# Linear attention in row and column quarters of the array, in one run of steps, with its last tail put off

## The chip, the cores and the metric

The program runs on one core of one Trainium2 chip, as one launch. The metric is the time of one execution on the device in microseconds (us); less is better. TensorE (PE in the profile) multiplies from SBUF into PSUM, which here is eight banks of 128 x 512 fp32; VectorE (DVE) and ScalarE (ACT) read PSUM; GpSimd (POOL) works on SBUF only. TensorE's clock is granted at one of two levels, 1.2 and 2.4 GHz, and the profile gives the granted share (0.5 or 1.0).

## The reference, cut to what matters

The program is a decoder of twelve sublayers on `x` of 16 sequences of 128 tokens of 256 numbers, each ending in a residual and a layer norm. The change lies in the eleventh, a linear attention of `x` over a context of the same shape, with 16 heads of 16 numbers and 64 features per head:

```python
def _L3_xattn_ref(query, key, value, attention_mask, Wq, bq, Wk, bk, Wv, bv, Wqf, Wkf, Wo, bo):
    q = heads(query, Wq, bq, Sq)          # (b, 16, 128, 16)
    k = heads(key, Wk, bk, Sk)
    v = heads(value, Wv, bv, Sk)
    q_prime = jax.nn.relu(jnp.einsum('bhnd,fd->bhnf', q, Wqf))
    k_prime = jax.nn.relu(jnp.einsum('bhnd,fd->bhnf', k, Wkf))
    k_prime = k_prime * attention_mask[:, None, :, None]
    kv = jnp.einsum('bhnf,bhne->bhfe', k_prime, v)
    qkv = jnp.einsum('bhmf,bhfe->bhme', q_prime, kv)
    k_sum = jnp.sum(k_prime, axis=2)
    qk_sum = jnp.einsum('bhmf,bhf->bhm', q_prime, k_sum)[..., None]
    out = qkv / (qk_sum + 1e-08)
    return out.transpose(0, 2, 1, 3).reshape(B, Sq, H) @ Wo.T + bo
x = _layernorm(x + _L3_xattn_ref(x, ctx_2048, ctx_2048, mask_BxS2_ff1, ...))
```

## The kernel before

All sublayers share one scheme. `x` lies in SBUF by rows (`c.x`) and by columns (`c.xT`), the context by columns (`c.cxT`). The 16 sequences are four groups of four (`NG`, `GB`), 512 tokens each (`GT`). A sublayer is one block with an instruction list per engine, and between blocks stands a barrier of all engines. The next sublayer's weights are loaded by SyncE while one runs; those of the sublayer after the linear attention (`top4_moe`) are 10.5 MB. All data are fp32: one multiply in the code is two records in the trace, each with its own weight load.

The `Tail` of a group adds the residual to the output in banks 6 and 7 (`xs`), takes mean and variance (DVE), the reciprocal root (POOL), normalises (`xn`, DVE), stores the rows (POOL), and turns them into columns (eight transposes on PE, L353, two copies on ACT, L360 and L362). In the linear attention all of this comes at the end of each group (`tail.pe`, `tail.act`, `tail.dve`). Sublayers in `LATE_TAIL` instead run a group's tail inside the next group's work, and between two neighbours in that list (`tail.defer`, `tail.pending`) the last group's statistics, norm and transposes fall into the follower. `top4_moe` is in the list, `linear_attention` is not.

`linear_attention` (L2240) runs a loop over the four groups, and all per-sequence buffers but PSUM's are single. In a group:

- bias of the output: two multiplies of a row of ones (L2376) open banks 6 and 7;
- `query_features` (L2327): eight multiplies of 128x128 weights (block-diagonal `Wqf`, eight heads of 16 rows) with 512 columns of `qT`, into banks 0 and 1 by turns; ACT takes them out with the ReLU (L2421). Between them `values` (L2317 bias, L2320) and the copy by DVE (L2451);
- for each sequence: `key_features` (L2334, two multiplies of 512 columns into banks 2 and 3), which DVE takes out with ReLU and mask (L2458); `keys_values` (L2343, eight multiplies of 34 columns into bank 4), cut to the block's own heads by DVE (L2475); `outputs` (L2352, eight multiplies of 34 columns, weights from `qf`) into bank 5; DVE adds 1e-8, inverts 16 numbers a row and scales (L2465, L2466, L2468); `turn` (L2361) transposes the result, ACT copies it (L2425), and `out` (L2369) multiplies with `Wo` into banks 6 and 7;
- `project` (L2305) of the next group: 16 records of 512 columns into banks 0 to 3, taken out by ACT (L2414); then the group's tail.

PE takes its list in order, so what stands in it behind a waiting multiply waits too.

## Time and profile before

| what | us |
|---|---|
| median of three runs | 4761.51 (4760.37 to 4768.65) |
| the profiled execution, its own time | 4775.41 |
| its span, first to last instruction | 4773.7 |
| PE busy in the span | 3822.6 (80%) |
| DVE / ACT / POOL busy | 2689.7 / 1596.7 / 166.9 |
| granted TensorE clock, mean | 0.875 |
| linear attention, from its first multiply (3844.20) to that of the next sublayer (4134.00) | 289.8 |

The sublayers run one after another, so a change in one is read in the stretch of that one: its PE busy time, its clock, and what each engine waits for. A PE record's printed duration goes past the start of the next one (records overlap in the array); what a group of records costs is the distance from its first start to the next group's first start.

### The profile page before, as it was taken

Reading aid. Unit: us, or ns where it says so; the run is one execution under the profiler, and the core shown is the slowest. Engines: PE = TensorE matmul, PEld = TensorE weight load, DVE = VectorE, ACT = ScalarE, POOL = GpSimd, SP = SyncE. Lnnn points to the kernel's source line nnn. Section 1 sums busy time; section 2 is a strip of 40 time slices with the busy share of each in tenths; the row PEclk is TensorE's granted clock in tenths of the full one; section 3 lists DMA queues with packets and bytes.
Section 4 is the critical chain, followed back from the end, with each engine's and each line's share of the span. In section 5 each row is a group of like instructions: output and inputs, shape, how many; then the busy total and the mean of one; then the engine's idle time right before and its main releaser. Section 6 shows DMA issues by size and latency. Waiting matters only on the chain. (4 is left out here: it accounts for less than half of the span.)

```text
span 4773.7 us, 49541 instructions
## 1 busy us (share of the span) xinstructions
PE 3822.6 (80%) x15318; PEld 2371.0 (50%) x15334; DVE 2689.7 (56%) x5959; ACT 1596.7 (33%) x3986; POOL 166.9 (3%) x231
## 2 busy tenths in 40 slices
PE   6770766664998999989979976677668888899998
PEld 4440432222665666656655543344445545555555
DVE  4549358886776776767733346767535522223322
ACT  3331122233554545545511112256524411111111
POOL 0000000001000000000000000000000000000000
PEclk8875887776999999999989988778888878799999
DMA  1000010000000000000000000000000020000000
GB/s 51 0 0 20 8 71 0 0 0 35 1 1 2 1 1 1 1 1 36 15 26 1 0 18 0 0 21 0 1 24 0 0 93 0 0 0 1 0 1 18
DMA packets 9911, 53.91 MB, mean 11 GB/s; under 512 B 4180, under 2 KB 4581, under 8 KB 7272
## 3 DMA queue, kind: packets, MB, share of 16 engines
q1 hardware_dynamic: 9560, 49.23, 2.7%
q8 instruction: 108, 1.77, 0.2%
q10 hardware_dynamic: 144, 2.10, 0.1%
q14 instruction: 99, 0.81, 0.1%
HBM read 49.23 MB, written 2.10 MB: 11 GB/s over the span
## 5 line engine op out<-in xcount | busy, mean ns | idle before, releaser
L586 PE MATMUL bank<-x_cols,arena 128*128 128x512 f32 x1408 | 643.0, 600 | 17.4 <-DVE arena L677 13.5
L586 PEld LDWEIGHTS bank<-x_cols,arena 128*128 128x128 f32 x1408 | 268.5, 193 | 286.6 <-issue 262.3
L3052 PE MATMUL bank<-arena 128*128 128x512 f32 x768 | 367.8, 602 | 47.3 <-DVE arena L3356 26.9
L677 DVE TENSOR_TENSOR arena<-arena,bank 128x512 f32<-128x512 f32 x176 | 121.2, 689 | 497.6 <-PE bank L595 497.4
L639 ACT ACTIVATE arena<-bank 128x512 f32<-128x512 f32 x176 | 105.0, 598 | 780.2 <-PE bank L586 780.2
L616 PE MATMUL bank<-arena 128*128 128x256 f32 x1408 | 332.3, 378 | 0.0
L616 PEld LDWEIGHTS bank<-arena 128*128 128x128 f32 x1408 | 267.0, 190 | 90.4 <-issue 57.0
L1465 PE MATMUL bank<-arena,ident 128*128 128x512 f32 x256 | 170.8, 802 | 136.8 <-DVE arena L1615 136.7
L3121 PE MATMUL bank<-arena,xs 128*128 128x256 f32 x1024 | 248.7, 386 | 0.4 <-DVE xs L3326 0.3
L3224 ACT ACTIVATE arena<-bank,arena 128x128 f32<-128x128 f32 x512 | 181.3, 367 | 192.2 <-DVE arena L3386 192.2
L3062 PE MATMUL bank<-arena 128*128 128x512 f32 x384 | 203.1, 611 | 45.9 <-ACT arena L3213 35.3
L3121 PEld LDWEIGHTS bank<-arena,xs 128*128 128x128 f32 x1024 | 197.4, 193 | 80.5 <-issue 53.9
L3052 PEld LDWEIGHTS bank<-arena 128*128 128x128 f32 x768 | 138.0, 193 | 160.1 <-issue 157.0
L673 DVE TENSOR_TENSOR arena<-arena,bank 128x512 f32<-128x512 f32 x176 | 120.9, 687 | 164.8 <-PE bank L616 143.9
L3204 ACT ACTIVATE arena<-bank 128x512 f32<-128x512 f32 x192 | 114.9, 599 | 274.8 <-PE bank L3052 274.8
L3379 DVE SCALAR_TENSOR_TENSOR arena<-bank,arena 128x512 f32<-128x512 f32 x192 | 144.2, 751 | 110.6 <-ACT arena L3216 94.4
L353 PE MATMUL bank<-ident,xn 128*128 128x128 f32 x256 | 54.5, 384 | 149.0 <-DVE xn L330 149.0
L3089 PEld LDWEIGHTS bank<-arena 128*128 128x128 f32 x1024 | 133.3, 191 | 62.8 <-issue 62.8
L1465 PEld LDWEIGHTS bank<-arena,ident 128*128 128x128 f32 x256 | 53.0, 229 | 223.1 <-DVE arena L1615 203.8
L3213 ACT ACTIVATE arena<-bank,eps 128x512 f32<-128x512 f32 x192 | 133.5, 696 | 88.2 <-DVE arena L3381 69.4
L1536 ACT ACTIVATE arena<-arena 128x508 f32<-128x508 f32 x128 | 85.1, 712 | 216.6 <-DVE arena L1615 200.8
L1610 DVE TENSOR_TENSOR_SCAN arena<-arena 128x512 f32<-128x512 f32 x128 | 149.3, 1207 | 0.0
(433 smaller groups left out, 7180.5 us busy)
## 6 DMA issues: line engine op xcount, KB each, us to landing
arena<-in_L1x_wproj SPq DMA_DIRECT2D x1, 4096.0 KB, 11.9
arena<-in_L_wg SPq DMA_DIRECT2D x1, 3584.0 KB
arena<-in_L_wu SPq DMA_DIRECT2D x1, 3584.0 KB
arena<-in_L_wd SPq DMA_DIRECT2D x1, 3584.0 KB
arena<-in_L_w SPq DMA_DIRECT2D x3, 768.0 KB
arena<-in_ctx ACTq DMA_DIRECT2D x1, 2048.0 KB, 12.3
x_rows<-in_x SPq DMA_DIRECT2D x1, 2048.0 KB, 12.1
arena<-in_L_ffn_proj SPq DMA_DIRECT2D x2, 1024.0 KB
```

The lines of the kernel that those rows point to most:

```text
L586: last = nc.tensor.matmul(c.bank[bank + q % 2][:, :], weight[:, k, lo:lo + P], c.xT[:, k, g * GT:(g + 1) * GT], start=k == 0, stop=k == DC ...
L616: last = nc.tensor.matmul(tail.y_bank(i), h[:, q % 2, i * P:(i + 1) * P], wd[:, (j + first) % J, :], start=j == 0 and i % 2 == 0, stop=j = ...
L677: nc.vector.tensor_tensor(h[:, q % 2, :], au[:, q % 2, :], c.bank[4][:, :], ALU.mult)\
L1465: nc.tensor.matmul(c.bank[k][:, :], c.ident[:, :], hc[:, k, :], start=n == 1, stop=n == N, skip_group_check=True)\
L1610: ready[k] = link.mark(nc.vector.tensor_tensor_scan(h[:, k, :], da[:, k, :], dbu[:, k, :], 0.0, ALU.mult, ALU.add))
L3052: last = nc.tensor.matmul(c.bank[m % 2][:, :], w[:, k, :], src[:, k, :], start=k == 0, stop=k == DC - 1)
L3062: nc.tensor.matmul(c.bank[2][:, :], var128, sq[:, m % 2, :], start=True, stop=True)\
L3089: last = nc.tensor.matmul(c.bank[4 + m % 2][:, (2 * i + q) * P:(2 * i + q + 1) * P], heads[:, n % 2, q, tok], heads[:, n % 2, 2, tok], sta ...
L3121: last = nc.tensor.matmul(tail.y_bank(2 * h + i), cat[:, h, 2 * i + q, :], wp[:, PER * n + q, :], start=first, stop=n == UNITS - 1 and q = ...
L3213: nc.scalar.activation(rs, c.bank[2][:, :], ACT.Ln, bias=c.eps[:, 0:1])\
L3224: last = nc.scalar.activation(p[:, m % 2, j, :], c.bank[4 + m % 2][:, j * P:(j + 1) * P], ACT.Exp, bias=neg[:, m % 2, j:j + 1], accum_out= ...
L3379: link.after(stt(out=dst, in0=c.bank[m % 2][:, :], scalar=head_w[:, j:j + 1], in1=rs, op0=ALU.mult, op1=ALU.mult))
```

## The change

The work of a group of weights is laid out anew, in four parts.

Features in row quarters: a 16-number head pair block of 32 rows is multiplied alone, with weights of 32x128 from rows 0-31, 32-63, 64-95 or 96-127 (`quad(q)`); two such quarters alternate, each with a PSUM bank of its own (`query_features` with 256 columns, `key_features` with 128).

Outputs and denominators in column quarters: `kv` (128x32 per pair of heads) and `ks` (the key sums spread over the same 32 columns) are the weights, `qf` is moved, 128 columns, and the results land already turned, values in one half of bank 5 and denominators in the other, in 32-partition quarters that rotate q = 0, 1, 2, 3. The transposes of the result (L2361), ACT's copy of it and the two bias multiplies go; DVE now inverts 256 numbers a row instead of 16.

Sequences in steps over all groups: the loop over groups is gone; 19 steps are written out, and step n holds the features of sequence n, `keys_values` of n-1, `outputs` of n-2 and `out` of n-3. Buffers are doubled. Features, values, projections and the tail's transposes share banks 0 and 1 through one counter (`free_bank`). The ReLU of the keys moves from DVE to ACT, the mask to POOL (on the values and their column of ones), the value bias and the output bias to POOL.

Late tails: the tail of group g is spread over steps 6+4g (sum), 7+4g (statistics), 8+4g (norm) and 9+4g (transposes); `linear_attention` joins `LATE_TAIL`, so the last group's statistics, norm, store, transposes and copies move into `top4_moe`. The buffers start at another place of the arena (21600).

```diff
--- before.py
+++ after.py
@@ -2243,31 +2243,44 @@
     nc, tail = c.nc, c.tail
     HEADS, HD, FD = 16, 16, 64
-    PAIRS = HEADS // 2
-    W = 2 * HD + 2
+    PAIRS, QUADS = HEADS // 2, 4
+    PAIR = 2 * HD
+    W = PAIR + 1
+    STEPS = B + 3
 ...
+    v = room.take(2, 2 * PAIRS, W)
+    qf = room.take(2, PAIRS, 2 * P)
+    kf = room.take(2, HEADS * FD)
+    kv, ks = room.take(2, PAIRS, PAIR), room.take(2, PAIRS, PAIR)
+    den, oT = room.take(DC * P), room.take(DC, P)
 ...
+        (mask, "mask"))), (bv, t["L3x_bv"].to_broadcast([P, D])), (bo, t["L3x_bo"].to_broadcast([P, 2 * D])))
     following = yield weights
 ...
+    def quad(q):
+        return slice(q * QUAD, (q + 1) * QUAD)
+    def tail_due(n, lag):
+        g, i = divmod(n - 6 - lag, GB)
+        return g if i == 0 and (0 <= g < NG or g == -1 and tail.pending and lag > 0) else None
     with nc.Block() as block:
         @block.sync
         def _(sp):
@@ -2275,208 +2288,296 @@
         @block.gpsimd
         def _(pool):
 ...
+            def values(m):
+                slot = v[:, m % 2, :, :]
+                link = Chain(pool, s["v_chain"])
+                pool.wait_ge(s["v_copied"], m + 1)
+                link.after(nc.gpsimd.tensor_tensor(
+                    slot[:, :, 0:PAIR].rearrange("p (i j) d -> p i j d", i=2),
+                    slot[:, :, 0:PAIR].rearrange("p (i j) d -> p i j d", i=2),
+                    bv.rearrange("p (j d) -> p j d", j=PAIRS).unsqueeze(1).to_broadcast([P, 2, PAIRS, PAIR]), ALU.add))
+                link.after(nc.gpsimd.memset(slot[:, :, PAIR:W], 1.0))
+                for i in range(2):
+                    rows = slot[:, i * PAIRS:(i + 1) * PAIRS, :]
+                    last = nc.gpsimd.tensor_scalar(rows, rows, mask[:, 2 * m + i:2 * m + i + 1], None, ALU.mult)
+                last.then_inc(s["v_ready"], 1)
+                link.restart()
+            def add_bias(g):
+                tail.x_rows_ready(pool, g, n0)
+                rows = c.x[:, g * GB:(g + 1) * GB, :]
+                nc.gpsimd.tensor_tensor(rows, rows, bo[:, 0:D].unsqueeze(1).to_broadcast([P, GB, D]), ALU.add)\
+                    .then_inc(s["biased"], 1)
 ...
+            values(0)
+            for n in range(STEPS):
+                if n % 2 and n + 1 < B:
+                    values((n + 1) // 2)
+                if n in (0, 1, 2):
+                    add_bias(n)
+                if n == 6:
+                    add_bias(NG - 1)
+                if tail_due(n, 1) is not None and not (tail.defer and tail_due(n, 1) == NG - 1):
+                    tail.pool_rstd(pool, n0 + tail_due(n, 1))
+                    tail.pool_store(pool, tail_due(n, 1) % NG, n0 + tail_due(n, 1))
 ...
         @block.tensor
         def _(pe):
 ...
+            def free_bank():
+                k = next(fills)
+                if k >= 2:
+                    pe.wait_ge(s["copied"], k - 1)
+                return c.bank[k % 2], k + 1
+            def project(g, w, source, done):
+                if source is c.xT:
+                    tail.pe_x_ready(pe, g, n0)
+                for j in range(DC):
+                    bank, done[g] = free_bank()
+                    for k in range(DC):
+                        last = nc.tensor.matmul(bank[:, :], w[:, k, j * P:(j + 1) * P],
+                                                source[:, k, g * GT:(g + 1) * GT], start=k == 0, stop=k == DC - 1)
+                    last.then_inc(s["filled"], 1)
+            def values(m):
+                bank, _ = free_bank()
+                for i in range(2):
+                    for k in range(DC):
+                        last = nc.tensor.matmul(bank[:, i * D:(i + 1) * D], c.cxT[:, k, (2 * m + i) * P:(2 * m + i + 1) * P],
+                                                wv[:, k, :], start=k == 0, stop=k == DC - 1)
+                last.then_inc(s["filled"], 1)
+            def query_features(u, part):
+                g, half = divmod(u, 2)
+                pe.wait_ge(s["copied"], queries_at[g])
+                bank0, _ = free_bank()
+                bank1, features_at[u] = free_bank()
+                for r in range(DC):
+                    for q, bank in ((2 * part, bank0), (2 * part + 1, bank1)):
+                        last = nc.tensor.matmul(bank[:, r * 2 * P:(r + 1) * 2 * P], wqf[quad(q), q * P:(q + 1) * P],
+                                                qT[quad(q), r, half * 2 * P:(half + 1) * 2 * P], start=True, stop=True)
+                        if r == DC - 1:
+                            last.then_inc(s["filled"], 1)
+            def turn(n, k):
+                g = tail_due(n, 3)
+                if g is not None:
+                    bank, _ = free_bank()
+                    tail.pe_turn(pe, n0 + g, k, bank)
+            def key_features(n, part):
+                g, i = divmod(n, GB)
 ...
+                    pe.wait_ge(s["copied"], keys_at[g])
+                if part:
+                    pe.wait_ge(s["kf_half"], 2 * n + 2)
+                else:
+                    pe.wait_ge(s["kf_copied"], n)
+                for r in range(DC):
+                    for q, bank in ((part, c.bank[2]), (2 + part, c.bank[3])):
+                        last = nc.tensor.matmul(bank[:, (2 * part + r) * P:(2 * part + r + 1) * P],
+                                                kT[quad(q), r, i * P:(i + 1) * P], wkf[quad(q), q * P:(q + 1) * P],
+                                                start=True, stop=True)
+                        if r == DC - 1:
+                            last.then_inc(s["kf_ps" if part else "kf_half"], 1)
+            def keys_values(n):
+                pe.wait_ge(s["kf_copied"], n + 1)
+                pe.wait_ge(s["v_ready"], n // 2 + 1)
+                pe.wait_ge(s["kv_copied"], n)
+                for j in range(PAIRS):
+                    at = 2 * (j % QUADS) + j // QUADS
+                    last = nc.tensor.matmul(c.bank[4][:, j * W:(j + 1) * W], kf[:, n % 2, at * P:(at + 1) * P],
+                                            v[:, n // 2 % 2, n % 2 * PAIRS + j, :], start=True, stop=True)
+                last.then_inc(s["kv_ps"], 1)
+            def outputs(n):
+                pe.wait_ge(s["copied"], features_at[n // 2])
+                pe.wait_ge(s["kv_copied"], n + 1)
+                pe.wait_ge(s["o_ready"], n)
+                for part, by in enumerate((kv, ks)):
+                    for r in range(DC):
+                        for q in range(QUADS):
+                            j = QUADS * r + q
+                            last = nc.tensor.matmul(c.bank[5][quad(q), (DC * part + r) * P:(DC * part + r + 1) * P],
+                                                    by[:, n % 2, j, :], qf[:, n // 2 % 2, j, n % 2 * P:(n % 2 + 1) * P],
+                                                    start=True, stop=True)
+                last.then_inc(s["o_ps"], 1)
+            def out(n):
+                g, i = divmod(n, GB)
+                if i == 0:
+                    tail.pe_may_write(pe, n0 + g)
+                pe.wait_ge(s["o_ready"], n + 1)
 ...
+                    last = nc.tensor.matmul(tail.y_bank(i), oT[:, k, :], wo[:, k, :], start=i % 2 == 0 and k == 0,
 ...
+            project(0, wk, c.cxT, keys_at)
+            project(0, wq, c.xT, queries_at)
+            values(0)
+            for n in range(STEPS):
+                g, i = divmod(n, GB)
+                if n < B:
+                    key_features(n, 0)
+                    if i % 2 == 0:
+                        query_features(n // 2, 0)
+                    if i == 1:
+                        turn(n, 0)
+                    if i == 3 and n + 1 < B:
+                        values((n + 1) // 2)
+                    key_features(n, 1)
+                if 0 <= n - 1 < B:
+                    keys_values(n - 1)
+                if n < B:
+                    if i % 2 == 0:
+                        query_features(n // 2, 1)
+                    if i == 1:
+                        values((n + 1) // 2)
+                    if i == 3 and g + 1 < NG:
+                        project(g + 1, wk, c.cxT, keys_at)
+                        project(g + 1, wq, c.xT, queries_at)
+                if 0 <= n - 3 < B:
+                    out(n - 3)
+                if 0 <= n - 2 < B:
+                    outputs(n - 2)
+                if i == 1:
+                    if n >= B:
+                        turn(n, 0)
+                    turn(n, 1)
+            if not tail.defer:
+                for k in range(DC):
+                    bank, _ = free_bank()
+                    tail.pe_turn(pe, n0 + NG - 1, k, bank)
         @block.scalar
         def _(act):
 ...
+            reads, fills = iter(range(1000)), iter(range(1000))
+            def filled_bank():
+                act.wait_ge(s["filled"], next(fills) + 1)
+                return c.bank[next(reads) % 2]
 ...
+            def key_features(n):
+                act.wait_ge(s["kf_ps"], 2 * n + 2)
+                if n >= 2:
+                    act.wait_ge(s["kv_ps"], n - 1)
+                for r in range(DC):
+                    last = nc.scalar.activation(kf[:, n % 2, r * 8 * FD:(r + 1) * 8 * FD], c.bank[2 + r][:, :], ACT.Relu)
+                last.then_inc(s["kf_copied"], 1)
 ...
+            for n in range(STEPS):
+                g, i = divmod(n, GB)
+                if n < B:
+                    if i % 2 == 0:
+                        query_features(n // 2, 0)
+                    if i == 1:
+                        columns(n, 0)
+                    if i == 3 and n + 1 < B:
+                        values((n + 1) // 2)
+                    key_features(n)
+                    if i % 2 == 0:
+                        query_features(n // 2, 1)
+                    if i == 1:
+                        values((n + 1) // 2)
+                    if i == 3 and g + 1 < NG:
+                        project(kT, bk)
+                        project(qT, bq)
 ...
         @block.vector
         def _(dve):
 ...
+            def normalise(n):
+                dve.wait_ge(s["o_ps"], n + 1)
+                link.after(nc.vector.tensor_scalar(den, c.bank[5][:, DC * P:2 * DC * P], 1e-8, None, ALU.add))
+                link.after(nc.vector.reciprocal(den, den))
+                nc.vector.tensor_tensor(oT.rearrange("p k l -> p (k l)"), c.bank[5][:, 0:DC * P], den, ALU.mult)\
+                    .then_inc(s["o_ready"], 1)
+                dve.wait_ge(s["o_ready"], n + 1)
+            def keys_values(n):
+                dve.wait_ge(s["kv_ps"], n + 1)
+                if n >= 2:
+                    dve.wait_ge(s["o_ps"], n - 1)
+                got = c.bank[4][:, 0:PAIRS * W].rearrange("p (j w) -> p j w", j=PAIRS)
+                mine = own.unsqueeze(1).to_broadcast([P, PAIRS, PAIR])
+                nc.vector.tensor_tensor(kv[:, n % 2, :, :], got[:, :, 0:PAIR], mine, ALU.mult)
+                nc.vector.tensor_tensor(ks[:, n % 2, :, :], got[:, :, PAIR:W].to_broadcast([P, PAIRS, PAIR]), mine,
+                                        ALU.mult).then_inc(s["kv_copied"], 1)
+            dve.wait_ge(s["own"], 3)
+            for n in range(STEPS):
+                if 0 <= n - 3 < B:
+                    normalise(n - 3)
+                if 0 <= n - 1 < B:
+                    keys_values(n - 1)
+                g = tail_due(n, 0)
+                if g is not None:
+                    dve.wait_ge(s["out_ready"], GB * (g + 1))
+                    dve.wait_ge(s["biased"], g + 1)
+                    tail.dve_take(dve, g, n0 + g)
+                g = tail_due(n, 1)
+                if g is not None:
+                    tail.dve_stats(dve, n0 + g)
+                g = tail_due(n, 2)
+                if g is not None:
+                    tail.dve_norm(dve, n0 + g)
+            if not tail.defer:
+                tail.dve_stats(dve, n0 + NG - 1)
+                tail.dve_norm(dve, n0 + NG - 1)
 ...
@@ -3567,10 +3668,10 @@
-LATE_TAIL = (gelu_ffn, ternary_ffn, zone_moe, top4_moe)
+LATE_TAIL = (gelu_ffn, ternary_ffn, zone_moe, linear_attention, top4_moe)
 ...
-          (linear_attention, 24400), (top4_moe, 0)]
+          (linear_attention, 21600), (top4_moe, 0)]
 ...
```

## Rows read from the trace of the kernel before

**Rows 1.** Busy time by stretch; columns as in the first line (PEclk is the granted share)

```profile
core 0: us, PE busy (x) PEld busy (x) DVE busy (x) ACT busy (x) POOL busy (x), PEclk, DMA share, GB/s
3844.20:4134.00 289.80, 251.76 (x945) 157.74 (x945) 68.92 (x184) 39.01 (x72) 14.32 (x19) 0.79 0.09 38
3956.70:3960.10 3.40, 3.40 (x9) 1.85 (x9) 0.44 (x1) 0.39 (x1) 0.00 (x0) 0.50 0.00 0
3209.20:3256.90 47.70, 41.86 (x316) 24.63 (x312) 38.75 (x94) 36.37 (x124) 0.00 (x0) 1.00 0.00 0
...
4200.00:4770.00 570.00, 559.51 (x1822) 330.17 (x1820) 168.37 (x340) 76.67 (x124) 8.98 (x12) 0.99 0.01 2
```

**Rows 2.** Waits of PE in the linear attention: us in total, times, longest

```profile
PE bank L2343 <- DVE arena L2458: 6.9, 4, 1.7
...
PE bank L2305 <- PE bank L2369: 2.0, 3, 0.7
```

**Rows 3.** PE in order of time, one sequence at full clock: start, us, engine, line

```profile
3961.29 1.87 PE L2352 MATMUL bank<-arena 128*128 128x34 f32 x16
3962.99 1.95 PE L2343 MATMUL bank<-arena 128*128 128x34 f32 x16
3964.78 0.42 PE L2361 MATMUL bank<-ident,arena 128*128 128x128 f32 x2
3965.03 1.88 PE L2334 MATMUL bank<-arena 128*128 128x512 f32 x4
3966.75 1.03 PE L2369 MATMUL bank<-arena 128*128 128x256 f32 x4
3967.61 1.87 PE L2352 MATMUL bank<-arena 128*128 128x34 f32 x16
```

**Rows 4.** PE in order of time in two other sublayers that use quarters

```profile
3209.55 1.13 PE L2752 MATMUL bank<-arena 32*128 32x256 f32 x8
3210.61 1.10 PE L2765 MATMUL bank<-ident,arena 128*128 128x128 f32 x8
3211.64 1.06 PE L2776 MATMUL bank<-arena 128*32 128x256 f32 x8
3212.64 1.13 PE L2752 MATMUL bank<-arena 32*128 32x256 f32 x8
...
3212.64 0.48 PE L2752 MATMUL bank<-arena 32*128 32x256 f32 x2
...
3667.34 1.16 PE L2077 MATMUL bank<-arena 16*128 16x128 f32 x16
3668.43 1.09 PE L2088 MATMUL bank<-ident,arena 128*128 128x128 f32 x8
```

**Rows 5.** Groups by shape: busy us, mean ns of one, idle before

```profile
L1335 DVE RECIPROCAL arena<-arena 128x1024 f32<-128x1024 f32 x4 | 26.2, 6546 | 0.0
...
L2451 DVE COPY arena<-bank 128x256 f32<-128x256 f32 x16 | 6.8, 425 | 101.7 <-PE bank L2320 101.7
...
L2421 ACT ACTIVATE arena<-bank 128x512 f32<-128x512 f32 x32 | 19.1, 598 | 46.5 <-PE bank L2327 46.5
...
L3005 POOL TENSOR_TENSOR arena<-arena 128x1024 f32<-128x1024 f32 x2 | 3.9, 1990 | 0.0
```

**Rows 6.** PE in order of time, the first projections of the sublayer

```profile
3844.22 5.29 PE L2305 MATMUL bank<-x_cols,arena 128*128 128x512 f32 x8 [2.42 <-DVEq L2443]
3849.35 3.60 PE L2305 MATMUL bank<-ctx_cols,arena 128*128 128x512 f32 x8
3852.87 1.98 PE L2376 MATMUL bank<-arena,ones 1*128 1x512 f32 x4
```

**Rows 7.** The end of the sublayer in order of time, all engines

```profile
4123.36 1.29 DVE L315 TENSOR_TENSOR xs<-bank,x_rows 128x512 f32<-128x512 f32 x2 [3.41 <-PEq L2397]
...
4132.08 0.59 ACT L362 ACTIVATE x_cols<-bank 128x512 f32<-128x512 f32 x1
4133.97 3.49 PEld L744 LDWEIGHTS bank<-arena,x_cols 128*128 128x128 f32 x16 [2.89 <-issue]
```

More of the change, by code:

```diff
@@ L2356, in turn @@
-            def turn(g, i):
-                pe.wait_ge(s["o_ready"], g * GB + i + 2)
-                pe.wait_ge(s["ot_copied"], g * GB + i + 1)
-                c.alone(pe)
-                for k in range(DC):
-                    last = nc.tensor.transpose(c.bank[0][:, k * P:(k + 1) * P], o[:, k * P:(k + 1) * P],
-                                               c.ident[:, :])
-                last.then_inc(s["ot_ps"], 1)
-            def out(g, i):
-                pe.wait_ge(s["ot_copied"], g * GB + i + 2)
-                c.alone(pe)
-                for k in range(DC):
-                    last = nc.tensor.matmul(tail.y_bank(i), oT[:, k, :], wo[:, k, :], start=False,
+            fills = iter(range(1000))
@@ L2418, in group @@
-            def group(g, ahead):
-                for j in range(PAIRS):
-                    act.wait_ge(s["qf_ps"], g * PAIRS + j + 1)
-                    nc.scalar.activation(qf[:, j, :], c.bank[j % 2][:, :], ACT.Relu)\
-                        .then_inc(s["qf_copied"], 1)
-                for i in range(GB):
-                    act.wait_ge(s["ot_ps"], g * GB + i + 1)
-                    nc.scalar.activation(oT.rearrange("p k l -> p (k l)"), c.bank[0][:, 0:DC * P],
-                                         ACT.Copy).then_inc(s["ot_copied"], 1)
-                if ahead is not None:
-                    project(ahead)
-                tail.act(act, g, g + n0)
@@ new lines, in columns @@
+            def columns(n, k):
+                g = tail_due(n, 3)
+                if g is not None:
+                    bank = c.bank[next(reads) % 2]
+                    tail.act_cols(act, g % NG, n0 + g, k, bank)
+                    tail.pe_half_copied(act, n0 + g, k)
+                    act.sem_inc(s["copied"], 1)
+            def key_features(n):
[5 more added lines that the diff above has]
+                last.then_inc(s["kf_copied"], 1)
@@ L2439, in _ @@
+            if not tail.defer:
+                for k in range(DC):
+                    tail.act_cols(act, NG - 1, n0 + NG - 1, k, c.bank[next(reads) % 2])
         @block.vector
@@ L2482, in latent_attention @@
+            if not tail.defer:
+                tail.dve_stats(dve, n0 + NG - 1)
+                tail.dve_norm(dve, n0 + NG - 1)
 def latent_attention(c, t, at):
```

194 lines of the change are left out of this document (35 added, 159 removed).

## The prediction, made before the changed kernel had run

> **What bounds the kernel now.** I read the end of the chain of waits first: it holds only the last sublayer's last tail and says nothing of this one, so I went by stretches. The linear attention takes 289.8 us; PE is busy 251.8 of it, DVE 68.9, ACT 39.0 [rows 1]. So PE sets the time here, and three things make it up. **Work**, priced at full clock by the distance between starts in one undisturbed sequence [rows 3]: a 512-column record costs 1.72/4 = 0.43, a 256-column one 0.86/4 = 0.215, sixteen 34-column records 1.70 (outputs) or 1.79 (keys_values; with 34 columns it is the weight load of each that is paid), the result's transposes 0.25; eight tail transposes cost 1.03 (L2765) [rows 4]. For the whole sublayer: projections, query features and key features 64 records each, 3 x 27.5; values and out 64 each of 256 columns, 2 x 13.8; value bias 32 x 0.215 = 6.9; output bias 16 x 0.43 = 6.9; keys_values 28.6; outputs 27.2; turns 4.0; tail transposes 4.1. Sum 187.8. **Idle** PE: 289.8 - 251.8 = 38.0, of which the waits for the mask on DVE are 6.9 and PE's waits for its own last multiply 2.0, 0.67 each [rows 2]; more comes at the end, where from the last sum on DVE (4123.36) to the next sublayer (4133.97) hardly anything overlaps [rows 7]. **Clock**: the rest, 64.0; the granted share is 0.79, and falls follow waits or runs of 34-column multiplies (after one such run: 3.4 us at 0.50, which is 1.2 GHz) [rows 1].
>
> **Row quarters.** Query features: 4 multiplies of 32x128 weights on 256 columns, two quarters by turns, is exactly the L2752 row: 8 records in 1.06 [rows 4]. Alone they would need 8 x 0.215 = 1.72; the two records that start together at 3212.64 show why they don't. 16 such sets: 17.0 instead of 27.5. Key features: 8 multiplies on 128 columns; nearest row L2077, 16 records in 1.09 [rows 4] (16 rows instead of 32). 16 x 1.09 = 17.4 instead of 27.5. These prices hold one change between whole and quartered array each (four pairs of records are 4 x 0.215 = 0.86, the rest 0.2). In the last step of a group the values part the two halves of key_features: three more changes, 0.7 with rounding.
>
> **Column quarters.** Outputs are now 16 multiplies, 32 records, of 128x32 weights on 128 columns, with four quarters in rotation. No row shows four at once. Bounds: four at once gives 8 rounds of the 128-column records of L2077, 1.09; two at once, as L2776 does with 256 columns (8 records in 1.00, i.e. 1.00/8 a record where alone it is 0.215 [rows 4]), gives 16 rounds, 2.18; one at a time 32 x 0.11 = 3.5. I take 1.09: in the rows the array takes at once all that the program offers in different quarters (the two that start together at 3212.64), and here it offers four. 16 x 1.09 = 17.4 instead of 27.2; turns (4.0) and both bias multiplies (13.8) go, and ACT's copies of the turned result with them.
> The Trainium skill ("TensorE: Matmul & The Clock Gate", Measured speedup vs the span model) gives 3.07x for four row quarters and 2.38x for three column ones, which no run here shows; by 3.07x the outputs would be an estimated 32 x 0.11 / 3.07 = 1.1 a sequence, so it speaks for the lower bound, and the sum would be the same.
>
> **What stays.** Projections 27.5, values 13.8, out 13.8, keys_values 28.6 (33 columns for 34: no difference, the weight load is paid). Tail transposes 3 x 1.03 = 3.1. New sum of PE work: 27.5 + 13.8 + 13.8 + 28.6 + 17.0 + 17.4 + 17.4 + 3.1 = 138.6, that is 49.2 less.
>
> **Work beside it.** ACT per sequence: keys 2 x 0.6, queries 2 x 0.6, values 0.3, projections 0.6 to 0.7, tail 0.2: 3.6 (L2421) [rows 5]. DVE: add, scale, and the two masked copies at about 0.43 each as L2451 [rows 5], the inverse of 256 numbers a quarter of L1335, 1.64: 3.4, and its tail at under 5 a group: 4.6. POOL: bias of 512 numbers 1.0 (half of L3005's 1.99), two masks of 264 numbers at about 0.5, ones 0.1: 2.1 per two sequences, and four output biases of 2.0. PE needs 138.6/16 = 8.7 a sequence, so all of it costs nothing while it stays beside; if that cover is gone the scaling chain on DVE shows, 2.5 + 0.5 for the hand-overs = 3.0 a step. In the steady order it has room: between outputs(n-3) at the end of step n-1 and out(n-3) late in step n stand key features 1.09, keys_values 1.79 and queries, values or projections of 1.7 or more, 4.6 at least. The queues that new waits hold up: at `kf_half` PE waits for its own multiplies, with the other half of the features, keys_values and out behind it; query features, values or transposes mostly lie between, but in the second step of a group little does: 4 x 0.67 = 2.7 [rows 2]. At `free_bank` PE waits for ACT's copies, 1.2 a pair, behind 2.3 of key features and keys_values: nothing, except in steps 0 and 1, where there are no keys_values yet: 2.0. POOL waits in order for each tail's variance and norm, and holds the values behind it; those are due more than one step later: nothing. No DMA is moved; the two biases are now loaded into all rows, one sublayer earlier, and PE's first multiply did not wait for a load [rows 6].
>
> **The ends.** Start: at half clock until about 3847.5; the first 8 records take 5.13 instead of 3.44 [rows 6]: 1.7. The waits of steps 0 and 1 may bring one or two such half-clock stretches of 3.4 [rows 1]: 3.4 lost. End: no features are left to hide the chain on DVE: out(13) waits 3.0 - 1.8 = 1.2, out(14) 3.0, out(15) 3.0 - 1.0 (transposes beside it) = 2.0; then 0.2 and the sum on DVE, 1.3 [rows 7]: 7.7. Some 7 us of multiplies lie between these waits, at half clock: 7.0 more. From the last work to the next sublayer's first weight load 1.3, as now (4132.67 to 4133.97) [rows 7]. What the late tail removes is the stretch from 4124.7 to 4132.7; what it adds in `top4_moe`: 8 transposes and a change of bank, 1.1 on PE, which is busy 559.5 of 570 there; statistics and norm on DVE (busy 168 of 570), two copies on ACT, three short steps on POOL lie beside it [rows 1].
>
> **The sum.** 138.6 + 0.7 + 2.7 + 2.0 + 1.7 + 3.4 + 7.7 + 7.0 + 1.3 = 165.1 for the sublayer, instead of 289.8: 124.7 less, less 1.1 in the follower: 123.6. The profiled execution took 4775.4, which gives 4651.8; it lay 13.9 above the median of the runs, so against the median 4761.5 the forecast is 4638.
>
> **The rivals.**
> Two column quarters at once: 16 x 1.09 = 17.4 more, 4655. For it: only pairs are seen. Against: nothing in the rows limits to two.
> The clock falls as it does now: 64.0 on 187.8 is 34%; on 138.6 that is 47 instead of the 12.1 in my sum, 35 more, 4673. For it: keys_values stays a run of 34-column multiplies. Against: 1.8 us of it now stands between other multiplies, where today it and the outputs follow each other for 3.5 [rows 3], and the waits inside a group go; a sublayer of quarters and transposes held 1.00 for 47.7 us [rows 1].
> The copies become the bound: if the scaling chain's 3.0 shows in every step, 48 more, 4686. For it: PE gets faster, and DVE inverts 256 numbers a row instead of 16. Against: 4.6 us of cover, above. The Trainium skill ("TensorEngine Tiling (Array Packing)", PSUM Bottleneck) says that tiling speeds up multiplies but not the emptying of PSUM, which may become the bottleneck; that is this rival, and no row here bears it out at 3.6 and 4.6 against 8.7.
> Quarters do not overlap, so the change doesn't do what it says: features 27.5 and 28, outputs 56: 60 more, 4698. Against: both quarter forms are in the rows.
> Slower: the quartered array does not keep the clock up. At 1.2 GHz throughout and two column quarters at once PE's work is 2 x (138.6 + 17.4) = 312, with waits and ends of 15 it is 327, 37 slower than now: 4800. It turns into a loss where the mean granted share falls below 156/274 = 0.57. Against it stands the same 47.7 us at 1.00.
>
> **How the numbers follow.** Forecast 50% (4622 to 4650, from the half-clock terms of 12 and a few us of waits), two quarters 20%, clock 14%, copies 7%, no overlap 4%, slower 3%; 2% for less than 4622. The range 4618 to 4678 takes in the forecast, two quarters, and most of the clock's case. Slower by over 0.2% (10 us, about what a measurement can tell from no change) 3%, within it 1%, faster 96%.
>
> **What would show it.** The outputs' line should have 32 records in 1.1 (2.2 for the first rival); query features 8 in 1.06; key features 16 in about 1.1; a group of four sequences in the middle some 36 us; PEclk near 1.0 from the third step to the last; PE waiting for DVE's scaling only in the last three steps; the next sublayer beginning some 165 after the first projection. Wrong would be a step whose longest wait is that for ACT or DVE in the middle, a share under 0.9 there, or column quarters that start one by one.

## The result, and the profile after

The changed kernel takes **4661.35 us** (median of four runs, 4648.26 to 4667.79), the kernel before 4765.08 beside it (4760.37 to 4771.98): ratio 0.9778, 95% interval 0.9759 to 0.9797. The profiled execution of after took 4661.42, its span is 4659.7. The forecast was 4638; the range, 4618 to 4678, holds the time, and the forecast's own range (4622 to 4650) does not.

Busy time by stretch of the kernel after: the sublayer; steps 0 and 1; two groups of four steps in the middle; the last six steps in two parts; all that follows.

```profile
core 0: us, PE busy (x) PEld busy (x) DVE busy (x) ACT busy (x) POOL busy (x), PEclk, DMA share, GB/s
3839.43:4018.19 178.76, 170.80 (x1369) 126.87 (x1369) 67.81 (x124) 53.25 (x94) 41.84 (x48) 0.82 0.15 63
3848.01:3869.17 21.16, 19.96 (x129) 16.95 (x127) 1.51 (x4) 8.18 (x15) 9.92 (x10) 0.76 0.89 382
3884.12:3922.08 37.96, 37.87 (x340) 28.19 (x337) 16.40 (x30) 12.42 (x22) 9.92 (x11) 0.91 0.01 1
3922.08:3963.16 41.08, 40.90 (x349) 30.02 (x345) 17.70 (x34) 13.61 (x24) 8.64 (x11) 0.88 0.01 1
3982.37:4003.16 20.79, 20.70 (x133) 15.97 (x132) 11.39 (x26) 2.17 (x4) 1.24 (x2) 0.51 0.01 2
4003.16:4018.19 15.03, 8.82 (x82) 6.23 (x81) 6.84 (x10) 1.19 (x2) 1.04 (x1) 0.61 0.00 0
4018.19:4659.70 641.51, 623.66 (x2024) 367.60 (x2024) 191.26 (x406) 90.96 (x145) 11.23 (x15) 0.98 0.01 4
```

The first row answers to the first of [rows 1]: 178.8 us instead of 289.8. A sublayer splits into three parts: idle is its time less PE's busy time, lost to half clock is half of PE's busy time in the stretches granted 0.50, and the rest is work at full clock. In after these are the stretches at 0.50 in which PE is busy:

```profile
3839.43:3842.75 3.32, 3.32 (x4) 1.46 (x5) 0.00 (x0) 0.00 (x0) 0.29 (x3) 0.50 0.73 226
3852.99:3863.23 10.24, 10.08 (x46) 9.06 (x47) 0.76 (x2) 3.11 (x6) 3.38 (x3) 0.50 1.02 436
3893.95:3897.36 3.41, 3.41 (x12) 2.87 (x12) 0.75 (x2) 0.00 (x0) 0.00 (x0) 0.50 0.00 0
3904.19:3907.60 3.41, 3.41 (x24) 1.98 (x24) 0.91 (x3) 1.08 (x2) 0.08 (x1) 0.50 0.00 0
3941.73:3951.97 10.24, 10.24 (x62) 6.79 (x60) 4.37 (x7) 1.29 (x3) 0.00 (x0) 0.50 0.00 0
3982.69:4013.41 30.72, 27.83 (x208) 21.19 (x204) 15.59 (x31) 2.66 (x5) 2.28 (x3) 0.50 0.00 1
```

| us | before | forecast | after |
|---|---|---|---|
| work at full clock | 199.3 | 139.3 | 141.7 |
| lost to half clock | 52.4 | 12.1 | 29.1 |
| PE idle | 38.0 | 13.7 | 8.0 |
| sublayer | 289.8 | 165.1 | 178.8 |

The work came out within 2.4 us, the waits were fewer, and the clock cost 17 us more than forecast. The two middle groups show it: PE is idle for 0.1 to 0.2 us there, yet the granted share is 0.91 and 0.88, and in the last steps it is 0.51 with PE busy 20.70 of 20.79.

PE of after in order of time: the block of an even step, then a piece at full clock and one at half clock (start, us, engine, line).

```profile
3898.68 1.08 PE L2415 MATMUL bank<-arena 128*32 128x128 f32 x32
3899.70 0.59 PE L2391 MATMUL bank<-arena 32*128 32x128 f32 x5
3900.03 0.48 PE L2370 MATMUL bank<-arena 32*128 32x256 f32 x1
3900.03 0.38 PE L2391 MATMUL bank<-arena 32*128 32x128 f32 x3
...
3901.53 1.97 PE L2403 MATMUL bank<-arena 128*128 128x33 f32 x16
...
3925.81 1.13 PE L2370 MATMUL bank<-arena 32*128 32x256 f32 x8
3926.88 1.13 PE L2426 MATMUL bank<-arena 128*128 128x256 f32 x4
3927.94 1.08 PE L2415 MATMUL bank<-arena 128*32 128x128 f32 x32
3928.95 0.71 PE L2391 MATMUL bank<-arena 32*128 32x128 f32 x8
3929.59 0.66 PE L295 MATMUL bank<-ident,xn 128*128 128x128 f32 x4
...
3942.92 2.08 PE L2426 MATMUL bank<-arena 128*128 128x256 f32 x4
3944.92 1.94 PE L2415 MATMUL bank<-arena 128*32 128x128 f32 x32
```

From start to next start: outputs (L2415) 1.01 and 1.02 us for 32 records, query features (L2370) 1.07, half the key features (L2391) 0.64, so 1.28 a step. Where both feature lines stand together (3899.70 to 3901.53) the three pieces take 1.83, less than 1.28 + 1.07, because their records mix.

Waits of PE in the sublayer of after (us in total, times, longest):

```profile
PE bank L2426 <- DVE arena L2547: 3.9, 2, 2.8
PE bank L744 <- PEq L122: 2.4, 1, 2.4
PE bank L2351 <- PEq L122: 2.0, 1, 2.0
PE bank L2370 <- ACT arena L2490: 0.8, 1, 0.8
```

The end of the sublayer of after in order of time (in brackets the idle time before, and what ended it):

```profile
4007.89 2.08 PE L2426 MATMUL bank<-arena 128*128 128x256 f32 x4 [2.79 <-DVE arena L2547]
...
4014.70 1.13 PE L2426 MATMUL bank<-arena 128*128 128x256 f32 x4 [1.06 <-DVE arena L2547]
4015.93 1.29 DVE L239 TENSOR_TENSOR xs<-bank,x_rows 128x512 f32<-128x512 f32 x2 [1.28 <-PE bank L2426]
4018.19 3.57 PE L744 MATMUL bank<-arena,x_cols 128*128 128x17 f32 x16 [2.36 <-PEq L122]
```

Of the waits of before, these three stand beside those of [rows 2]:

```profile
PE bank L2376 <- ACT x_cols L362: 7.8, 3, 2.6
PE bank L353 <- DVE xn L330: 6.4, 1, 6.4
PE bank L2369 <- ACT arena L2425: 4.5, 8, 0.6
```

The waits for the tail at the end of a group (its copies L362, its norm L330), for the mask, for PE's own last multiply and for copies of the turned result are gone; what is left is DVE's scaling in the last two steps, 1.6 us for ACT's copies, and the change to the next sublayer. (The wait of L2351 lies just ahead of the sublayer's first multiply.) From the sum on DVE to the next sublayer 2.3 us pass, where before it was 10.6 [rows 7].

### The profile page after: what moved, and what is told of

Read it like the earlier page. It is cut to its first block and busy times, and to the rows that moved or that the text cites. A ratio compares the mean times of both kernels' runs of the same rounds, so it can differ in the third digit from the quotient of the medians.

```text
span 4659.7 us, 50180 instructions
## 1 busy us (share of the span) xinstructions
PE 3742.4 (80%) x15766; PEld 2338.9 (50%) x15766; DVE 2690.2 (58%) x5911; ACT 1612.8 (35%) x4010; POOL 196.2 (4%) x259
## 5 line engine op out<-in xcount | busy, mean ns | idle before, releaser
L353 PE MATMUL bank<-ident,xn 128*128 128x128 f32 x224 | 49.4, 393 | 142.6 <-DVE xn L330 142.6
```

## The experiments

Theory A: the time left over is lost to a clock that falls because the new work, not a wait, lets it fall. Rival B: the falls follow waits, as the prediction had it, and in the last steps come from the scaling chain. Beside them stand questions on single terms. The expectations letter their theories each for itself: theory B of e2, e4, e5 and e6 and theory A of e9 are A here, and both theories of e11 and of e12 are forms of A. Every sublayer runs from the first multiply of the linear attention to the first L744 of the next, split as above, in one traced execution of each kernel; the ratio is to the kernel before on the same chip.

| run | sublayer | work | lost | idle | median | ratio (95%) |
|---|---|---|---|---|---|---|
| after | 178.8 | 141.7 | 29.1 | 8.0 | 4661.35 | 0.9778 (0.9759 to 0.9797) |
| e1 | 174.9 | 142.7 | 22.9 | 9.3 | 4664.87 | 0.9797 (0.9780 to 0.9814) |
| e8 | 181.2 | 149.6 | 22.0 | 9.6 | 4662.77, one run | |
| e2 | 178.0 | 163.9 | 5.7 | 8.5 | 4658.42 | 0.9782 (0.9766 to 0.9799) |
| e11 | 172.3 | 158.0 | 5.4 | 8.9 | 4654.37 | 0.9763 (0.9746 to 0.9779) |
| e12 | 167.6 | 154.8 | 5.1 | 7.8 | 4647.05 | 0.9742 (0.9726 to 0.9758) |
| e5 | 178.6 | 149.9 | 20.5 | 8.2 | 4659.16 | 0.9786 (0.9757 to 0.9814) |
| e3 | 186.2 | 142.6 | 30.1 | 13.4 | 4669.69 | 0.9809 (0.9791 to 0.9826) |
| e4 | 168.6 | 142.9 | 15.6 | 10.0 | 4646.15 | 0.9750 (0.9733 to 0.9766) |
| e6 | 165.7 | 148.9 | 5.4 | 11.4 | 4647.28 | 0.9749 (0.9733 to 0.9765) |
| e9 | 168.3 | 148.5 | 13.4 | 6.3 | 4647.82 | 0.9739 (0.9722 to 0.9755) |
| e7 | 163.7 | 150.7 | 6.7 | 6.3 | 4638.01 | 0.9727 (0.9711 to 0.9744) |
| e10 | 162.6 | 154.6 | 1.5 | 6.5 | 4637.60 | 0.9730 (0.9714 to 0.9746) |

### Do four column quarters run at once? (e1, e8)

e1 puts the sixteen multiplies of `outputs` in an order where only two quarters alternate:

```diff
-for r in range(DC):
-    for q in range(QUADS):
+for two in range(2):
+    for r, q in ((0, 2 * two), (0, 2 * two + 1), (1, 2 * two), (1, 2 * two + 1)):
```

> The outputs multiply the same 16 sets of weights, in an order in which only two column quarters alternate (0, 1, 0, 1, then 2, 3, 2, 3). Theory A, four quarters at once is what made the outputs cheap: 32 records take about 2.1 us instead of 1.02, and the sublayer grows by 16 x 1.1 = 17 us at full clock, up to 25 with half-clock stretches (4678 to 4686). Rival, the cost of outputs is set by the issue of the records and not by how many quarters are in rotation: 32 records stay at 1.0 to 1.1, no change in time.

e8 goes further and issues all eight multiplies of quarters 0 and 1 before those of 2 and 3:

```diff
+for two in range(2):
+    for part, r, q in [(part, r, 2 * two + q) for part in range(2) for r in range(DC) for q in range(2)]:
```

> In the order 0, 1, 0, 1 the trace showed records of quarters 2 and 3 beginning 20 ns after those of 0 and 1, ahead of their place. Here all eight multiplies of quarters 0 and 1 stand before all eight of 2 and 3. Theory C, the array takes a multiply of an idle quarter from further back in the queue, but not from eight multiplies back: 32 records take 1.7 to 2.0 us, first pairs, then pairs, and the sublayer grows by 10 to 17 us. Rival, it reaches that far too: 1.0 us, no change.

PE in order of time, `outputs` and what follows it, in e1 and then in e8:

```profile
3919.66 1.11 PE L2415 MATMUL bank<-arena 128*32 128x128 f32 x32
3920.70 0.59 PE L2391 MATMUL bank<-arena 32*128 32x128 f32 x5
```
```profile
3921.80 1.54 PE L2415 MATMUL bank<-arena 128*32 128x128 f32 x32
3923.27 0.59 PE L2391 MATMUL bank<-arena 32*128 32x128 f32 x5
```

The first records of `outputs` that start together, in after, e1 and e8 (each view takes in only the first 0.1 us of the line, so the count is the reading):

```profile
3898.68 0.32 PE L2415 MATMUL bank<-arena 128*32 128x128 f32 x4
```
```profile
3919.66 0.33 PE L2415 MATMUL bank<-arena 128*32 128x128 f32 x4
```
```profile
3921.80 0.30 PE L2415 MATMUL bank<-arena 128*32 128x128 f32 x2
```

e1: 1.04 us, as in after, with four records at the start: the order was no test of two at a time. e8: 1.47, 0.45 more than after, with two at the start; that is less than the 1.7 to 2.0 that its theory C forecast and than the 2.18 of the first rival. So the array takes multiplies for idle quarters from some way behind in the list, and how far it reaches sets the price; four quarters do run at once, and a price set by the issue alone, e1's rival, doesn't fit e8. e1's sublayer is 3.9 shorter although PE's work is 1.0 more, as 6 us less is lost to the clock, and its median is no shorter: the falls differ by that much between kernels that hardly differ, and a few us of them should not be explained.

### What lets the clock fall (e2, e11, e12, e5)

e2 takes the row quarters back (whole 128-row weights, zero outside the block), e11 does so for the query features alone, e12 for the key features alone:

```diff
-wqf[quad(q), q * P:(q + 1) * P], qT[quad(q), r, ...]
+wqf[:, q * P:(q + 1) * P], qT[:, r, ...]
-kT[quad(q), r, i * P:(i + 1) * P], wkf[quad(q), q * P:(q + 1) * P]
+kT[:, r, i * P:(i + 1) * P], wkf[:, q * P:(q + 1) * P]
```

> Query and key features with all 128 rows of the same block-diagonal tables (zeros elsewhere) in the same order, so without row quarters. Theory A, quarters save by overlapping in pairs: query features 8 records in 1.72 instead of 1.06, key features 16 records in 1.8 instead of 1.28, 10 + 8 = 18 us more at an equal clock (4679). Theory B, runs of quarter features and 33-column multiplies are what lets the clock fall in the middle steps: the middle steps hold 1.00 and up to 15 us come back, so that the total is about the same as with quarters (4661 to 4668). Rival to both: the clock falls as often as now and the time is 4680 or more.

> The changed kernel with whole rows for the query features alone (128x128 weights, 256 columns); key features stay in quarters. Work: 8 records in 1.75 us instead of 1.06, 16 times: 11 us more. Theory A: each of the two quartered steps lets the clock fall, about in proportion to its share of the stretch: half clock 62.7 goes to about 40, sublayer 178 to 179, as before, 4661. Theory B: it is the run of quartered key features and 33-column keys_values that lets it fall, so whole query features do not help: half clock 60, sublayer 189, 4671.

> The changed kernel with whole rows for the key features alone (16 records of 128 columns one after another); query features stay in quarters. Work: 16 records in 1.9 us instead of 1.28, 16 times: 10 us more. Theory A: as for the query features, half clock about 40, sublayer 178, 4660. Theory B: key features next to keys_values are what lets the clock fall, so with whole rows here it holds from step 1 to step 12: half clock 15 to 20, sublayer 167, 4649.

Busy time by stretch, columns as above: e2, e11 and e12, from soon after the sublayer's start to its last steps.

```profile
3841.00:3997.00 156.00, 155.82 (x1281) 127.38 (x1279) 57.53 (x109) 52.89 (x92) 40.27 (x44) 1.00 0.16 67
```
```profile
3838.30:3991.80 153.50, 150.98 (x1285) 114.46 (x1283) 59.71 (x113) 52.90 (x92) 40.47 (x44) 1.00 0.16 68
```
```profile
3841.00:3991.00 150.00, 148.33 (x1293) 115.89 (x1295) 60.20 (x114) 52.90 (x92) 40.46 (x44) 1.00 0.17 72
```

All three hold 1.00 for 150 us or more. That is against B in the middle groups, where after loses the clock and PE waits at most 0.18 us at a time in all four kernels (e11 once, like after); the fall of after at 3893.95 comes 29 us behind PE's last wait (3864.70). The falls are no accident of one execution: in after, e1 and e3, whose features and projections are the same, they begin 13.6, 54.5, 64.8, 102.3 and 143.3 us behind the first multiply. At the very end waits do go with falls: in e2, e11 and e12 the clock first falls (3998.0, 3991.9, 3991.1) during or within 1.4 us behind PE's first wait for DVE's scaling, 1.3 us long (to 3998.4, 3991.0, 3989.7). For steps 0 and 1 it leaves B open, since with slower features PE waits less for ACT there (in all 0 to 1.0 us in the sublayer instead of 1.6); e4 decides that, below. In e2 the quarters' gain (22.2 us of work) and their price (23.4 us of clock) cancel: the row quarters, which the sum gave 20.6 us, are worth nothing together with the rest of this change. In e11 and e12 one of the two is enough for the clock, at 16.3 and 13.1 us of work, so the sublayer is 6.5 and 11.1 shorter than after (of their intervals only that of e12 lies below that of after, and barely). Both expectations on which of the two matters fell: the losses don't share out in proportion (40 at half clock), and e12's forecast of 167 came true for a reason that e11 contradicts, since there key features still stand in quarters next to the keys_values. Either line in whole rows was enough, so in this order of steps it takes both in quarters to let the clock fall; by what the chip goes isn't settled here.

e5 puts one multiply of 248 columns behind each `keys_values`, whose result nobody reads:

```diff
+last = nc.tensor.matmul(c.bank[4][:, PAIRS * W:512], wq[:, 0, 0:P], c.cxT[:, 0, 0:512 - PAIRS * W], ...)
```

> The changed kernel with one more multiply in each step, behind keys_values: whole array, 248 columns, into the part of bank 4 that nobody reads, 0.41 us a step, 16 steps, 6.6 us of work that computes nothing needed. Theory B, the clock falls in runs in which PE does little but quarter features and 33-column multiplies: the half-clock time in the sublayer goes from 63 us to under 35, 14 us or more come back, and the sublayer takes about 171 instead of 178.8. Rival, falls are set by waits or by the quarters themselves: half-clock time stays, the sublayer takes 185.

Work +8.2, lost -8.6: no change in time, where 171 was forecast, and 42 us at half clock instead of under 35. It agrees with A in direction and is no gain; against e12 it is too little, or in the wrong place.

### The late tail (e3)

```diff
-LATE_TAIL = (gelu_ffn, ternary_ffn, zone_moe, linear_attention, top4_moe)
+LATE_TAIL = (gelu_ffn, ternary_ffn, zone_moe, top4_moe)
```

> The linear attention is taken out of the list of late tails, so that the last group's statistics, norm, transposes and copies are done before the barrier again. Theory: these lie in a row, 1.8 + 1.2 + 1.4 + 2 + 0.9 and hand-overs, 8 us more before the barrier, and 1 to 2 us less in the next sublayer: 6 to 7 us slower (4668). Rival: the next sublayer hides nothing of it either (its first units wait), then 0 to 2 us.

The end of e3 in order of time; statistics, norm, transposes and copies stand between the last sum and the next sublayer:

```profile
4011.03 1.29 DVE L239 TENSOR_TENSOR xs<-bank,x_rows 128x512 f32<-128x512 f32 x2 [1.28 <-PE bank L2426]
4015.63 1.38 DVE L281 TENSOR_SCALAR xn<-xs,mv,rstd 128x256 f32<-128x256 f32 x4 [1.46 <-issue]
4017.16 1.94 PE L295 MATMUL bank<-ident,xn 128*128 128x128 f32 x8 [6.22 <-DVE xn L281]
4020.69 0.58 PE L744 MATMUL bank<-arena,x_cols 128*128 128x17 f32 x2 [1.59 <-PEq L122]
```

9.7 us instead of 2.3: the late tail saves 7.4 in the sublayer. What follows takes 640.3 in e3 and 641.5 in after, so 6.2 is left, though that remainder scatters from 639.0 to 642.6 in kernels in which nothing in it was changed. The medians point the same way, with intervals that just overlap.

### Keeping the clock (e4, e6, e9, e7, e10)

In after the projections of a group come in one lump at the end of the group before it. e4 doubles `qT` and `kT` and gives each step a quarter of the next group's projections:

```diff
 key_features(n, 1)
+if g + 1 < NG:
+    w, source, done = ((wk, c.cxT, keys_at), (wq, c.xT, queries_at))[i // 2]
+    project(g + 1, w, source, done, (i % 2,))
...
-if i == 3 and g + 1 < NG:
-    project(g + 1, wk, c.cxT, keys_at)
-    project(g + 1, wq, c.xT, queries_at)
```

> The four projection fills of the next group, which stand together in each group's last step, are put one into each step, behind the key features (projected keys and queries get two buffers). PE's work is the same. Theory B, the clock falls where a run of quarter features and 33-column multiplies has no whole-array multiply of many columns in it: falls between the third and the twelfth step go, the granted share there is 1.00, 6 to 9 us less (4653). Rival, falls come from waits of PE alone: no change, within 3 us. Rival, new waits for banks 0 and 1: slower by 3 to 10 us.

Busy time by stretch, e4, up to step 12 and from there on:

```profile
3840.31:3970.02 129.71, 125.99 (x1155) 94.25 (x1155) 49.31 (x91) 49.87 (x88) 39.22 (x42) 1.00 0.19 81
3970.02:4005.52 35.50, 29.19 (x213) 21.91 (x209) 18.07 (x34) 3.37 (x6) 2.27 (x3) 0.55 0.00 1
```

The same work in another order holds the full clock as long as there are projections to spread, though PE waits for ACT in steps 0 and 1 as in after (1.7) and six times up to 0.5 us before a projection (2.0 in all). That is the plainest row for A. The sublayer is 10.2 shorter, where 6 to 9 was forecast; the intervals of e4 and after still overlap (up to 0.9766, from 0.9759). Left is the end, 0.55 from step 12 on. e6 takes whole rows there, e9 puts six 512-column multiplies that compute nothing into the waits of steps 16 to 18, e7 has these and e5's ballast from step 12 on, e10 these and e6's whole rows:

```diff
e6:  +wqf[quad(q) if u < 6 else slice(0, P), ...]        (key features: n < 12)
e7:  +if n >= 12:                                        (e5's multiply)
e7, e9, e10:
+for _ in range({16: 1, 17: 3, 18: 2}.get(n, 0)):
+    nc.tensor.matmul(c.bank[2][:, :], wq[:, 0, 0:P], c.cxT[:, 0, 0:GT], start=True, stop=True)
 out(n - 3)
```

> The spread projections, with the features of the last four sequences (steps 12 to 15, where no projection is left) on the whole rows of the tables instead of quarters. PE's work grows by 4 x 1.4 = 6 us. Theory B: the last fall then begins at step 16 instead of 12, the half-clock time goes from 35 us to about 12, 11 us come back; sublayer 164 instead of 168.6, total 4641 beside 4646. Rival, quarters are worth their work wherever they stand: 6 us slower.

> The spread projections of e4 with the six 512-column multiplies in the waits of steps 16 to 18 (their result goes nowhere), but without the ballast behind the keys_values of steps 13 to 16. In e4 the sublayer took 168.6 us with 35.4 at half clock, all of it from step 12 on and at the start; in e7, with both, 163.7 with 13.5 at half clock. Theory A: what holds the clock up in steps 12 to 15 is work of whole rows and many columns, so without the ballast the clock still falls there; the fillers alone then only fill waits: about 167 for the sublayer, half clock 30 or more, 4645. Theory B: the waits of steps 16 to 18 are what the clock is lost to: half clock under 20, sublayer 162, 4636.

> The spread projections with the 248-column multiply behind keys_values from step 12 on (2 us of work that computes nothing needed) and, in the last three steps, 1, 3 and 2 multiplies of 512 columns into a bank that is free, where PE otherwise waits for DVE's scaling. Theory B: the clock holds to the end of the sublayer, half-clock time from 35 us to under 10, sublayer about 158, and the next sublayer begins at full clock, 2 us more: 4634 to 4638. Rival, the added multiplies delay the scaling chain and cost what they save: 4646 or more.

> The spread projections, whole-row features in steps 12 to 15 (e6: sublayer 165.6, half clock 15.5) and the six multiplies in the waits of steps 16 to 18. Theory: the waits of e6 at the end are filled, the multiplies between them run at full clock: half clock about 8, sublayer 161 to 162, 4642. Rival: the fillers only delay the multiplies behind them, which DVE was about to free: sublayer 166 or more, 4648.

The last steps of e9, and e10 from step 0 to the end, by stretch:

```profile
3973.13:4008.64 35.51, 32.90 (x224) 22.71 (x224) 18.23 (x34) 3.37 (x6) 2.28 (x3) 0.66 0.00 1
```
```profile
3836.00:3995.00 159.00, 153.27 (x1378) 115.07 (x1376) 67.21 (x124) 53.45 (x94) 41.48 (x45) 1.00 0.16 68
```

e6 alone exchanges 6.0 of work and 1.4 of idle for 10.2 of clock: 2.9 less in the sublayer, nothing in the median. Its forecast of 4641 did not come. e9 alone exchanges 5.6 of work for 3.7 of idle and 2.2 of clock: nothing, as theory A said; its clock still falls in steps 12 to 15 (0.66 from step 12 to the end), with 27.0 us at half clock for the 30 or more of the expectation. Both together hold 1.00 to the end, 162.6. e7 still has 10.2 us at half clock behind step 12 and takes 163.7, where 158 was forecast. Both come to 4638, faster than either kernel, 16 and 15 us less than after in the sublayer; their intervals lie below that of after.

## Why the prediction was right, and where it was not

**The sum of work held**: 141.7 against 139.3, in part because errors of single terms cancel. Outputs, the term with no row of its own, took 1.02 instead of 1.09, and four quarters at once was the right choice (e8 prices what a bad order costs). Key features were mis-sized, 1.28 instead of 1.09 a step (16 rows of two other quarters were no price for these 32), 3.0 in all, and so were the even steps' mixed records, the other way, 0.52 eight times. What was to stay as it is grew: `out` took 1.06 behind query features and 0.95 behind whole-array work instead of 0.86, and keys_values 1.90 ahead of query features and 1.80 ahead of whole-array work instead of 1.79.

**The copies stayed beside**, as forecast, though three were dearer than their bounds. Groups of after (busy us, mean ns of one, idle before):

```profile
L2546 DVE RECIPROCAL arena<-arena 128x256 f32<-128x256 f32 x16 | 28.0, 1753 | 0.5
L2302 POOL TENSOR_SCALAR arena<-arena 128x264 f32<-128x264 f32 x16 | 15.0, 949 | 0.8
L2309 POOL TENSOR_TENSOR x_rows<-x_rows,arena 128x1024 f32<-128x1024 f32 x4 | 9.4, 2360 | 0.0
```

The mask takes 0.95 instead of about 0.5, the output bias 2.36 instead of 2.0, the inverse 1.75 instead of 1.64; with POOL busy 41.8 of 178.8 none shows.

**The waits** were 8.0 instead of 13.7. The 2.7 for `kf_half` did not come: no such wait is in the list, the other work between the halves covers it. DVE's scaling at the end cost 3.9 instead of 1.2 + 3.0 + 2.0 = 6.2, partly because PE at half clock takes twice as long for what stands between, which hides the chain; in e6, where the clock holds longer, that wait is 5.4.

**The clock was the step that failed.** The sum had 1.7 + 3.4 + 7.0 = 12.1 for it and tied every fall to a wait: at the start, behind the first steps' waits, and at the end. It measured 29.1. By the stretches at 0.50: the start 1.7, as forecast (8 records in 5.15 us, 3839.43 to 3844.58); steps 0 and 1 lost 10.08 / 2 = 5.0 for 3.4; the middle groups 3.4 + 5.1 = 8.5 for nothing; the last steps 27.83 / 2 = 13.9 for 7.0. The last steps were at half clock some 22 us before PE's first long wait there (4005.1), and the middle groups fell with PE idle for 0.1 and 0.2 us in all. One of the prediction's own signs of being wrong, a share under 0.9 in the middle, came: 0.88 in the second of these groups. The rival "the clock falls as it does now" came nearer to the mechanism, with 47, as it had falls without waits; but it laid them on the keys_values, which are the same in e2, e4, e11 and e12 at 1.00. Its price was read too high as well: the prediction put the work of before at 187.8 and took the rest, 64.0, for the clock, where the stretches at 0.50 give 199.3 and 52.4. What spoke against that rival, that a sublayer of quarters and transposes held 1.00 for 47.7 us [rows 1], did not carry over, and the row that did, 3.4 us at 0.50 behind a run of 34-column multiplies with PE busy all the time, was used for the size of a stretch only. The Trainium skill ("TensorE: Matmul & The Clock Gate", HAM oscillation) ties falls of the clock to gaps in PE's work; at the start here, behind 2.0 us of idle PE, and at the end of e2, e11 and e12 that agrees; in the middle and in the last steps of after it does not, where PE is busy 37.87 of 37.96 at 0.91 and 20.70 of 20.79 at 0.51.

That the range held the time is owed to the room it left for the rivals: 4661 lies between the 4655 of two quarters at once, which did not happen, and the 4673 of the clock, which had 14%.

**The late tail and the follower** held: 7.4 against 8.0 in the sublayer, 1.8 against 1.1 in `top4_moe` (641.5, where before it was 4773.7 - 4134.0 = 639.7); with its scatter of 639.0 to 642.6 the second is no test.

**The miss of 23.4** (4661.35 - 4638) adds up: sublayer 13.7, follower 0.7, less 4.8 since the sublayer began at 3839.4 and not at 3844.2, and 13.8 from the profiled execution: that of before lay 13.9 above its median, that of after 0.1. The prediction took a gain worked out in a long execution off a shorter median. The starts in the twelve experiments, with nothing changed ahead of them, run from 3832.2 to 3840.4, so 3844.2 was late; where the other 9 of the 13.9 lie no row shows.

What stays open: what the column quarters alone are worth (they were not run without the rest), by what the chip grants the clock, and how much the split of a sublayer differs between executions of one kernel, as each has one trace.

## What to carry to other kernels

A change that packs multiplies into quarters of the array should be costed twice, as work and as clock: here 22 us of work saved by the row quarters came back as 23 us lost at 1.2 GHz. Read the granted share of stretches in which PE never waits; where it is under 1, spreading the full-width multiplies evenly over the steps may win the clock back at no cost in work (10 us of the sublayer here, in one trace), and leaving one small multiply unpacked may be faster than packing it. Before a gain is taken off a median, ask how far the profiled execution lies from it.

## What the runs showed of the hardware

- Multiplies start out of the order of the list when their quarters are idle: in after a query-feature record (L2370, 3900.03) starts with three records of the key features that stand ahead of it still to come. That PE takes its list in order, as said ahead of the prediction, is thus too strict for quarters. In e1 and e8 the first records of quarters 2 and 3 (told by a start within 30 ns of another's, where records of one quarter start 109 ns apart) start with six records ahead of them still to come, of 8 and of 16. The Trainium skill ("TensorE: Matmul & The Clock Gate", The mechanism) has multiplies start strictly in order; the trace differs, and e1 (1.04 us for an order meant to allow two at a time) and e8 (1.47) bear the trace out.
- Four column quarters with 128 fp32 columns: 32 records in 1.02 us, 32 ns a record.
- PE busy without a gap does not keep 2.4 GHz: 15.97 us of weight loads and 20.70 of multiplies in a stretch of 20.79 ran at 0.51.
